# Edge counts of a graph network from one joint one-hot, with the ten first norms run inside the counting

## The chip, the cores and the metric

One core of a Trainium2 chip runs the whole program in one launch. The metric is the device time in microseconds (us) of that core; the lower, the better. TensorE (PE) multiplies matrices, VectorE (DVE), ScalarE (ACT) and GpSimd (POOL) work elementwise, and SyncE (SP) issues DMA transfers, as ACT and POOL can. Each engine executes its own instruction stream in order; the streams meet only in semaphores.

## The reference, cut to what matters

1250 nodes with 512 features, 21250 edges (`src`, `dst`, sorted by `dst`, every node with a loop). Four blocks of a transformer over the graph, then one relational layer:

```python
cond = silu(emb(node_vec) @ f_w1 + f_b1) @ f_w2 + f_b2
for i in range(4):
    y = layer_norm(x) * (1 + cond @ s1_w + s1_b) + (cond @ b1_w + b1_b)
    q, k, v = y @ wq + bq, y @ wk + bk, y @ wv + bv          # 4 heads of 128
    scores = einsum('ehd,ehd->eh', q[src], k[dst]) / sqrt(128)
    attn = segment_softmax(scores, src)                      # over the edges of each source
    x = x + segment_sum(attn * v[dst], src) @ wo + bo
    y = conditioned layer_norm(x);  x = x + relu(y @ m_w1 + m_b1) @ m_w2 + m_b2
x = layer_norm(x0 + x)
x = layer_norm(x + segment_sum(h_rel[type, src] * weight, dst) + h_bias)
```

The kernel computes attention densely: all 1250 x 1250 scores, to which it adds a bias of `sqrt(128) * ln(count)`, where `count[s, d]` is the number of edges from s to d, and a very large negative number where there is none. What stands below is about how these counts and the bias are made, and what is done around that.

## The kernel before, in words

The nodes are ten groups (here *tiles* or *windows*) of 125. `Lb` [125 partitions: source within its tile; 10 source tiles; 1250 targets] takes the bias.

**Up to the counting.** SP loads the edges, then 40 small pieces of condition weights into `wf` (L355 to L361), writes and reads back the least and largest target of each chunk of 128 edges (L363 to L370). DVE turns the edges into columns `ed` (L1087), computes the argument of the sine (L1093 to L1107), then the table of windows `tabc` (L1116 to L1153: first chunk, number of units of four chunks, a running sum), then the condition: exp, reciprocal (L1157), two small matmuls, `ct`. POOL splits `wf` into three bf16 parts `wsp` (L521 to L525) and `ct` into three parts `csp` (L528 to L532), and then gathers the 168 rows of relation coefficients (L534 to L547).

**SP's queue after that, in this order:** wait for `csp`, six transfers into `condS` (L381), all of `x` into `xs` (L384), ten copies of `x` into `x_dram` (L386), thirty writes of `wsp` into `stack_dram` (L392), a wait until all thirty have landed, the load of the first stack of condition weights (L396, semaphore `wo_in`), the weights of head 0.

**The counting** (L779 to L799 on PE, L1163 to L1195 on DVE, L617 to L625 on ACT). For each window w of 125 targets, for each unit of four chunks of 128 edges, DVE builds two one-hots per chunk: `OS` [128 edges, 1250 sources] (L1171) and `OD` [128 edges, 125 targets of this window] (L1172), and PE does ten matmuls of 125 columns, one per source tile, each with its own weight load. There are 5 units in each window, 200 chunks in all. PE is ahead or behind by at most four chunks (`oh_ready`, `oh_used`). Two sets of three PSUM banks alternate. While DVE makes the one-hots of window w+1, ACT does Relu(count - 1) and Ln(1 + ..) of window w (L623, L625); DVE then does the bias of window w in two passes (L1179, L1182).

**After the counting** DVE splits the weights of head 0 (L1232, L1234) and runs the first ten layer norms (`layer_norm`, `y_low`, L1256 to L1266): statistics on DVE, the root on ACT (L629), normalisation, scale and shift from PE's two matmuls of condition times stack (`cond_mm`, L803), four transposes (L812), copy on ACT (L605), low part on DVE (L1226). Then PE projects K and Q of head 0 (L858 to L860, 72 matmuls), and the loop over blocks and heads begins; DVE's first pass over scores is L1297.

Of the kernel before, what the change touches and what calls it, by code (L numbers as in the profile page):

```python
# [7 lines left out]
BF16 = mybir.dt.bfloat16  # L8
# [13 lines left out]
NEG = -1.0e30  # L22
PAD_DST = 2047
# [14 lines left out]
def graph_kernel(nc, A, out):  # L38
# [21 lines left out]
    CW, CU = NT, 4  # L60
# [15 lines left out]
    with ExitStack() as ctx:  # L76
# [88 lines left out]
        eps = small[:, 0:1]  # L165
        one, mone = small[:, 1:2], small[:, 2:3]
# [36 lines left out]
        FIRST_LN = [(ps_sc, ps_bi), ps_a]  # L203
# [4 lines left out]
        erow = KT[0:HALF, 0:4 * 2 * P].rearrange("p (a h r) -> p a h r", a=4, h=2)  # L208
        cmm = sb("cmm", [P, 2, 2])
# [33 lines left out]
        OD = work[:, CU * N // 2:CU * N // 2 + CU * P // 2].bitcast(BF16).rearrange("p (b n) -> p b n", b=CU)  # L243
# [28 lines left out]
        oh_ready oh_used cnt_done cnt_relu cnt_neg cnt_ln bias_done x_in memset_done  # L272
# [50 lines left out]
        def _(sp):  # L323
# [30 lines left out]
            sp.wait_ge(s["memset_done"], 2)  # L354
            for i in range(NB):  # L355
                for j, (w, b) in enumerate((("s1_w", "s1_b"), ("b1_w", "b1_b"), (None, "bo"), (None, "m_b2"),
                                            ("s2_w", "s2_b"), ("b2_w", "b2_b"))):
                    c = slice(j * D, (j + 1) * D)
                    if w:
                        load(wf[i * KS:i * KS + CD, c], A["L0_gnn_" + w][i], s["wf_in"])  # L360
                    load(wf[i * KS + CD:i * KS + KS, c], A["L0_gnn_" + b][i:i + 1], s["wf_in"])  # L361

# [52 lines left out]
            head_weights(0, 0, 0)  # L415
            with sp.Fori(0, NB) as i:
# [63 lines left out]
        def _(pool):  # L480
# [11 lines left out]
            ch(pool.memset(eps, 1e-5))  # L492
            ch(pool.memset(one, 1.0))
# [25 lines left out]

            pool.wait_ge(s["wf_in"], 16 * NB * 10)  # L520
            for a in range(3):  # L521
                ch(pool.tensor_copy(wsp[:, a], wf))
                if a < 2:
                    ch(pool.tensor_tensor(wf, wf, wsp[:, a], ALU.subtract))
            pool.sem_inc(s["wsp_ready"], 1)  # L525

            pool.wait_ge(s["ct_ready"], 1)
            for a in range(3):  # L528
                ch(pool.tensor_copy(csp[:, a], ct if a == 0 else cr))
                if a < 2:  # L530
                    ch(pool.tensor_tensor(cr, ct if a == 0 else cr, csp[:, a], ALU.subtract))
            pool.sem_inc(s["csp_ready"], 1)  # L532
# [60 lines left out]
        def counts(b):  # L593
            return bank(3 * b, 3)[0:TR, 0:NT * P].rearrange("p (t c) -> p t c", c=P)[:, :, 0:TR]
# [8 lines left out]
        def act_lnT(act, n, bk, dst):  # L603
            act.wait_ge(s["ln_t"], n + 1)
            act.activation(dst, ps_tt[bk][:, 0:KC * P].rearrange("p (k c) -> p k c", k=KC)[:, :, 0:TR],  # L605
                           ACT.Copy).then_inc(s["lnT_ready"], 1)

        @block.scalar
        def _(act):
            act.sem_inc(s["proj_ev"], 1)  # L610

            act.wait_ge(s["cond_emb"], 1)
            act.activation(emb, ph, ACT.Sin).then_inc(s["cond_emb"], 1)
            act.wait_ge(s["cond_h1"], 1)
            act.activation(ez, ps_s[0:CD, 0:N], ACT.Exp, bias=nb1, scale=-1.0).then_inc(s["cond_e"], 1)

            act.sem_inc(s["cnt_relu"], 2)  # L617
            with act.Fori(0, CW // 2) as wp:
                for b in range(2):
                    w = 2 * wp + b  # L620
                    act.wait_ge(s["cnt_done"], w + 1)
                    act.wait_ge(s["dve_cnt"], w + 1)
                    act.activation(lnt[:, b], counts(b), ACT.Relu, bias=mone[0:TR]).then_inc(s["cnt_relu"], 1)  # L623
                    act.wait_ge(s["cnt_relu"], w + 3)
                    act.activation(lnt[:, b], lnt[:, b], ACT.Ln, bias=one[0:TR]).then_inc(s["cnt_ln"], 1)  # L625

            for n in range(NT):
                act.wait_ge(s["stats"], n + 1)
                act.activation(sd[:, n % 4:n % 4 + 1], mv[:, n % 4, 1:2], ACT.Sqrt, bias=eps[0:TR]).then_inc(s["std"], 1)  # L629
                act_lnT(act, n, n % 2, yT_hi[:, :, n * TR:(n + 1) * TR])  # L630

            with act.Fori(0, NB) as i:
# [55 lines left out]
                for st in STEPS:  # L688
                    st = dict(st)
                    if "B" in st:  # L690
# [4 lines left out]
                        act_lnT(act, nb + n, (n + NT) % 2, y2T[:, :, (t % 2) * TR:(t % 2 + 1) * TR])  # L695
# [24 lines left out]
                    if "E" in st:  # L720
                        t = st["E"]
                        n = LNQ["D", t]
                        with act.If(i < NB - 1):
                            act_lnT(act, nb + n, (n + NT) % 2, yT_hi[:, :, t * TR:(t + 1) * TR])
# [24 lines left out]
        def _(pe):  # L749
# [13 lines left out]

            pe.wait_ge(s["cond_in"], 80)
            pe.wait_ge(s["cond_emb"], 2)
            pe.wait_ge(s["edge_cols"], 1)
            for c0, cn in CHUNKS:
                last = mm(ps_s[0:CD, c0:c0 + cn], fw1, emb[:, c0:c0 + cn])
            last.then_inc(s["cond_h1"], 1)

            pe.wait_ge(s["win_count"], 1)
# [732 lines left out]
```

## Time and profile before

| | |
|---|---|
| median of 3 runs | 2579.53 us (2577.85 to 2580.55) |
| the profiled execution | 2578.26 us |
| its span (first to last instruction) | 2576.5 us |
| PE busy | 2332.8 us (91%) |
| DVE, ACT, POOL busy | 48%, 29%, 17% |
| mean granted TensorE clock | 0.97 |

A line of the profile names the engine, the source line, the operation, output<-inputs, shapes and count; a time in brackets is how long the engine sat idle before it, and what released it. SPq is SP's queue of DMA issues.

### The profile page before, as it was taken

The page shows a single profiled execution, that of the slowest core. Times are in us where ns is not written, and L with a number is a line of the kernel's source. Part 1 is how long each engine was busy: PE and PEld are TensorE (multiplying, and loading weights), DVE is VectorE, ACT ScalarE, POOL GpSimd, SP SyncE. Part 2 cuts the span into 40 slices and gives each one's busy share as a digit, 9 for nine tenths or more (in the row PEclk, how much of TensorE's full clock was granted, in tenths as well). Part 3 has the DMA queues.
Part 4 walks back from the last instruction along what each step waited for, and adds up shares of the span by engine and source line. Part 5 has one row for each costly group of instructions (what it writes and reads, how often), then busy time and mean ns, then how long its engine had stood idle before and what let it go on. Part 6 is the DMA issues. An engine that isn't in the chain of part 4 may idle for free. (4 is left out here: it accounts for less than half of the span.)

```text
span 2576.5 us, 37883 instructions
## 1 busy us (share of the span) xinstructions
PE 2332.8 (91%) x12852; PEld 1800.0 (70%) x12853; DVE 1229.6 (48%) x2584; ACT 737.1 (29%) x1025; POOL 426.7 (17%) x494
## 2 busy tenths in 40 slices
PE   1877599999989999998999999899999959999998
PEld 0667388887658888755888876588886546666664
DVE  7877833334554333454443346444434544445442
ACT  0121144444114444311544431244443120010000
POOL 5555561000000000000000000000000035444440
PEclk9988699999999999999999999999999989999999
DMA  1211010003000000300000030000015144434441
GB/s 24 86 28 33 2 16 13 12 0 111 17 25 14 12 12 7 105 21 21 14 12 12 21 91 21 22 13 12 12 41 173 42 130 138 122 114 133 116 127 41
DMA packets 84558, 126.73 MB, mean 49 GB/s; under 512 B 20233, under 2 KB 45867, under 8 KB 84249
## 3 DMA queue, kind: packets, MB, share of 16 engines
q1 hardware_dynamic: 63033, 71.78, 9.3%
q0 software_dynamic: 21376, 53.14, 7.8%
q8 instruction: 73, 1.20, 0.2%
q14 instruction: 76, 0.62, 0.1%
HBM read 109.10 MB, written 18.08 MB: 49 GB/s over the span
## 5 line engine op out<-in xcount | busy, mean ns | idle before, releaser
L751 PE MATMUL ps<-hbuf 128*125 128x125 bf16 (+2 forms) x5200 | 718.7, 294 | 70.6 <-DVE hbuf L1172 31.6
L751 PEld LDWEIGHTS ps<-hbuf 128*125 128x125 bf16 (+2 forms) x5200 | 637.2, 178 | 182.7 <-issue 83.6
L1297 DVE CUSTOM_DVE_ANT_0 hbuf<-ps,arena 125x1250 f32<-125x1250 f32 x160 | 233.5, 1459 | 338.6 <-PE ps L751 338.6
L654 ACT ACTIVATE hbuf<-hbuf,small 125x1250 f32<-125x1250 f32 x160 | 214.2, 1339 | 347.2 <-DVE small L1302 347.2
L558 POOL CAST idx<-ed 128x5 int32 x40 | 7.8, 196 | 1712.2 <-DMA x_dram<-xs 1699.1
L751 PE MATMUL ps<-y_hi,w_hi 128*128 128x500 f32 (+1 forms) x576 | 214.0, 372 | 23.0 <-DVE y_lo L1226 22.4
L564 POOL DMA_INDIRECT hbuf<-x_dram,idx x200 | 193.5, 967 | 216.5 <-PE ps L751 178.4
L666 ACT ACTIVATE hbuf<-ps 125x1250 f32<-125x1250 f32 x160 | 194.6, 1216 | 45.3 <-PE ps L921 44.4
L751 PE MATMUL ps<-y_hi,w_lo 128*128 128x500 f32 (+1 forms) x576 | 206.0, 358 | 0.0
L751 PE MATMUL ps<-y_lo,w_hi 128*128 128x500 f32 (+1 forms) x576 | 205.9, 358 | 0.0
L921 PEld LDWEIGHTS ps<-ident,hbuf 125*125 125x125 f32 x1600 | 196.9, 188 | 6.7
L921 PE MATMUL ps<-ident,hbuf 125*125 125x125 f32 x1600 | 200.4, 272 | 0.0
L751 PE MATMUL ps<-arena,hbuf 128*125 128x512 f32 x384 | 180.4, 592 | 0.0
L540 POOL DMA_INDIRECT cfg<-in_L_gnn_w_comp,cfi x168 | 169.6, 1010 | 65.0 <-issue 47.8
L751 PE MATMUL ps<-hbuf,w 128*128 128x250 f32 x640 | 142.1, 380 | 12.2 <-ACT hbuf L605 12.1
L751 PEld LDWEIGHTS ps<-hbuf,w 128*128 128x128 f32 x640 | 120.7, 191 | 33.9 <-ACT hbuf L605 17.2
L751 PE MATMUL ps<-w,hbuf 128*125 128x512 f32 x320 | 143.9, 592 | 0.0
L751 PE MATMUL ps<-w,arena 128*125 128x512 f32 x320 | 143.9, 592 | 0.0
L1406 DVE TENSOR_TENSOR hbuf<-hbuf,ps 128x512 f32 x120 | 82.7, 689 | 123.9 <-PE ps L751 108.9
L751 PEld LDWEIGHTS ps<-y_hi,w_hi 128*128 128x128 f32 x576 | 110.9, 193 | 42.1 <-DVE y_lo L1226 23.5
L1272 DVE SCALAR_TENSOR_TENSOR qk_lo<-ps,bqk,qk_hi 128x500 fp32r<-128x500 f32 (+1 forms) x96 | 57.5, 645 | 172.6 <-ACT qk_hi L639 172.6
L751 PE MATMUL ps<-qk_lo,qk_hi 128*125 128x512 f32 (+1 forms) x480 | 130.7, 380 | 8.2 <-DVE qk_lo L1272 8.2
(180 smaller groups left out, 2733.8 us busy)
## 6 DMA issues: line engine op xcount, KB each, us to landing
xs<-x_dram SPq DMA_DIRECT2D x4, 2500.0 KB
x_dram<-xs SPq DMA_DIRECT2D x40, 250.0 KB
w<-in_L_gnn_m_w SPq DMA_DIRECT2D x8, 1024.0 KB, 6.6
arena<-in_L_gnn_bases SPq DMA_DIRECT2D x8, 1024.0 KB, 13.5
hbuf<-in_L_gnn_wq SPq DMA_DIRECT2D x16, 256.0 KB
hbuf<-in_L_gnn_wk SPq DMA_DIRECT2D x16, 256.0 KB
hbuf<-in_L_gnn_wv SPq DMA_DIRECT2D x16, 256.0 KB
w<-in_L_gnn_wo SPq DMA_DIRECT2D x4, 1024.0 KB
```

The source lines that it names most:

```text
L540: pool.indirect_dma_start(cfg[:, j, :], None, A["L1_gnn_w_comp"], bass.IndirectOffsetOnAxis(ap=cfi[:, j:j + 1], axis=0)).then_inc(s["cf_in ...
L558: pool.tensor_copy(idx[:, q % 2, :], ed[:, 0, ds(first + j, RG)]).then_inc(s["rg_idx"], 1)
L564: pool.indirect_dma_start(G[:, r, :], None, x1_dram, bass.IndirectOffsetOnAxis(ap=idx[:, q % 2, r:r + 1], axis=0)).then_inc(s["rg_in%d" % ...
L654: act.activation(S[0:TR, t % 2], S[0:TR, t % 2], ACT.Exp, bias=nmx[:, t:t + 1], scale=SCALE, accum_out=den[:, t:t + 1]).then_inc(s["exped" ...
L666: act.activation(PT[0:TR, q % 2, :, u * TR:(u + 1) * TR], ps_t3[0:TR, :, 0:TR], ACT.Copy).then_inc(s["pt_ready"], 1)
L751: return pe.matmul(o_, l_, r_, start=start, stop=stop)
L921: last = pe.transpose(ps_t3[0:TR, k, 0:TR], S[0:TR, t % 2, k * TR:(k + 1) * TR], ident[0:TR, 0:TR])
L1272: last = dve.scalar_tensor_tensor(qk_lo[:, m, c], src, bqk[:, m:m + 1], qk_hi[:, m, c].bitcast(F32), ALU.add, ALU.subtract)
L1297: dve.tensor_tensor_reduce(out=S[0:TR, t % 2], in0=ps_s[0:TR, 0:N], in1=Lb[:, t, :], scale=1.0, scalar=-3.0e38, op0=ALU.add, op1=ALU.max, ...
L1406: dve.tensor_tensor(to, to, bank(j % 4).rearrange("p (r n) -> p r n", n=WD), ALU.add).then_inc(s["rg_acc"], 1)
```

## The change

- **Joint one-hot.** Two keys per edge are made once: `erow_of`, the source within its tile, and `ekey` = 2048 x window + 125 x source tile + target within the window. For each chunk DVE makes `OS` [128, 1250] as (iota - ekey) == -2048 w, which marks source tile and target at once. `OA` [128, 125] marks the source within its tile. PE uses `OA` as weights and streams `OS`: three matmuls of 500, 500 and 250 columns instead of ten of 125.
- **Who builds `OA`.** ACT builds it for the first two chunks of each unit (two Abs, one Relu), in a hardware loop over the units; DVE builds the other two in one `tensor_tensor`.
- **Bias.** Counts start at -0.5. ACT does Relu, Ln and a scaling copy; DVE's bias is one pass instead of two: min(count x 2^101, that).
- **Order.** Windows are written out one after another. In each window w from 2 on, after its one-hots, DVE does the bias of w-1, the low part of tile w-3 and the whole first norm of tile w-2. ACT does, after the `OA` of window w, the copy of tile w-3, the three passes over the counts of w-1 and the root of tile w-2. PE does the transposes of tile w-3 before the matmuls of window w, and the condition matmuls of tile w-2 behind them. The condition's chain of exp, reciprocal and matmuls stands in windows 0 and 1. Four of the six projection pieces of K and Q are issued among the last norms.
- **Splits.** `wsp` and `csp` are split by ACT (casts) and DVE (subtractions) instead of POOL. ACT issues the 40 loads of `wf`; DVE computes the table of windows before the sine's argument.
- **SP.** `x` is no longer loaded whole; three buffers `xt` are loaded tile by tile. `condS` and the first three `xt` are queued behind the thirty writes to `stack_dram`.

The core of the diff:

```diff
 SP
-            sp.wait_ge(s["csp_ready"], 1)
-            for g, a in enumerate(COND_PART):
-                sp.dma_start(condS[g * KS:(g + 1) * KS, :], csp[:, a, :]).then_inc(s["condS_in"], 16)
             sp.wait_ge(s["wsp_ready"], 1)
-            sp.dma_start(xs, x_r).then_inc(s["x_in"], 16)
...
+            sp.wait_ge(s["csp_ready"], 1)
+            for g, a in enumerate(COND_PART):
+                sp.dma_start(condS[g * KS:(g + 1) * KS, :], csp[:, a, :]).then_inc(s["condS_in"], 16)
+            for t in range(3):
+                sp.dma_start(xt[:, t], x_r[:, t, :]).then_inc(s["xt_in%d" % t], 16)
             sp.wait_ge(s["wstack_out"], 16 * len(WEIGHT_PART) * (NB + 1))
             sp.dma_start(stack[0:KK, 4:6, :], stack_dram[:, 0:2, :]).then_inc(s["wo_in"], 16)
...
 ACT
+            def src_onehots(w):
...
+                with act.Fori(0, nu) as k_:
+                    act.wait_ge(s["a_ready"], u0 + k_ + 1)
+                    for j in range(CA):
+                        c = nc.s_assert_within(first + CU * k_ + j, 0, CHP - 1)
+                        act.activation(AD[:, j, 0:TR], iota16[:, 0:TR], ACT.Abs, bias=enegr[:, ds(c, 1)]
+                                       ).then_inc(s["a_abs"], 1)
+                    act.wait_ge(s["a_abs"], CA * u0 + CA * k_ + CA)
+                    act.wait_ge(s["oh_used"], CU * u0 + CU * k_ + CA)
+                    act.activation(OA[:, 0:CA, 0:TR], AD[:, 0:CA, 0:TR], ACT.Relu, bias=one, scale=-1.0
+                                   ).then_inc(s["a_ready"], 1)
...
+            for w in range(CW):
+                src_onehots(w)
...
+                if w >= 3:
+                    first_lnT(w - 3)
+                if w >= 2:
+                    log_counts(w - 1)
+                    first_std(w - 2)
...
 PE
+            def first_cond(n):
+                if n == 0:
+                    pe.wait_ge(s["condS_in"], 16 * len(COND_PART))
+                    pe.wait_ge(s["wo_in"], 16)
+                else:
+                    pe.wait_ge(s["y_low"], n)
+                cond_mm(n, n, 4, (bank(6), bank(7)))
...
+                        for b in range(3):
+                            tn = min(4, NT - 4 * b)
+                            last = mm(bank(b0 + b)[0:TR].rearrange("p (t c) -> p t c", c=P)[:, 0:tn, 0:TR],
+                                      OA[:, j, 0:TR],
+                                      OS[:, j, 4 * b * TR:(4 * b + tn) * TR].rearrange("p (t c) -> p t c", c=TR),
+                                      False, False)
...
+                if w >= 2:
+                    first_cond(w - 2)
...
 DVE
-                        dve.tensor_scalar(OS[:, j, :], iota16[:, 0:N], ed[:, 0, ds(c, 1)], None, ALU.is_equal)
-                        dve.tensor_scalar(OD[:, j, 0:TR], iota16[:, ds(w * TR, TR)], ed[:, 1, ds(c, 1)], None,
+                        dve.tensor_scalar(OS[:, j, :], iota16[:, 0:N], ekey[:, ds(c, 1)], -WSTEP * w, ALU.subtract,
                                           ALU.is_equal).then_inc(s["oh_ready"], 1)
...
+            for w in range(CW):
+                onehots(w)
...
+                if w >= 2:
+                    bias(w - 1)
+                    if w >= 3:
+                        first_low(w - 3)
+                    first_norm(w - 2)
+                if w == 4:
+                    dve.wait_ge(s["wo_in"], 16)
+                    split_qk(0)
+                    split_v(0)
+            bias(CW - 1)
+            for n in range(CW - 2, NT):
+                first_low(n - 1)
+                first_norm(n)
+            first_low(NT - 1)
```

## Rows read from the trace of the kernel before

**Rows 1.** The page: its span, and the granted TensorE clock in 40 slices.
```profile
span 2576.5 us, 37883 instructions
...
PEclk9988699999999999999999999999999989999999
```
**Rows 2.** Windows view: busy time and instructions by engine, granted clock, DMA share, GB/s.
```profile
0.00:70.50 70.50, 10.30 (x24) 2.72 (x25) 48.25 (x57) 6.39 (x5) 34.63 (x40) 1.00 0.12 22
70.50:275.80 205.30, 160.64 (x2060) 147.29 (x2060) 168.71 (x420) 39.23 (x30) 117.34 (x126) 0.87 0.18 46
275.80:323.20 47.40, 19.55 (x61) 11.16 (x61) 37.66 (x74) 7.81 (x20) 28.22 (x34) 0.50 0.06 2
323.20:339.70 16.50, 16.50 (x72) 13.99 (x73) 2.50 (x4) 2.28 (x4) 10.67 (x13) 0.81 0.07 4
```
**Rows 3.** Timeline of SP's queue: start, duration, issue, destination<-source.
```profile
22.49 0.79 SPq L365 DMA_DIRECT2D chunk_dram<-cmm  x2
29.19 0.83 SPq L369 DMA_DIRECT2D hbuf<-chunk_dram  x2
...
83.99 34.09 SPq L386 DMA_DIRECT2D x_dram<-in_x  x10
118.13 93.34 SPq L392 DMA_DIRECT2D stack_dram<-w  x30
231.16 0.28 SPq L396 DMA_DIRECT2D stack<-stack_dram  x1
```
**Rows 4.** Windows view of the transfers behind the issues of rows 3.
```profile
84.00:114.00 30.00, 25.11 (x354) 22.76 (x353) 24.61 (x70) 7.85 (x6) 14.37 (x16) 0.95 0.37 103
114.00:122.00 8.00, 8.00 (x111) 8.00 (x110) 6.92 (x21) 0.00 (x0) 4.68 (x6) 0.77 0.83 275
122.00:229.00 107.00, 83.84 (x1101) 77.44 (x1100) 85.59 (x225) 19.61 (x15) 59.08 (x64) 0.86 0.11 28
```
**Rows 5.** Timeline of DVE: chunk maxima, and the table of windows.
```profile
11.58 0.41 DVE L1084 TENSOR_REDUCE cmm<-hbuf 84x2 f32<-84x256 f32 x1
...
37.85 0.14 DVE L1116 CAST tc_<-tci 10x1 f32<-10x1 int32 x1 [0.15 <-DVE w L1107]
...
38.38 5.10 DVE L1119 TENSOR_SCALAR hbuf<-hbuf,tc_ 10x168 f32<-10x168 f32 x1
...
43.52 2.85 DVE L1120 SCALAR_TENSOR_TENSOR hbuf<-hbuf,tc_ 10x168 f32<-10x168 f32 x1
...
52.64 0.13 DVE L1152 CAST tci<-ps 10x1 int32<-10x1 f32 x1
```
**Rows 6.** Groups by line and shape, 0 to 345 us: busy, mean ns, idle before.
```profile
L1171 DVE TENSOR_SCALAR hbuf<-iota,ed 128x1250 bf16<-128x1250 f16 x200 | 111.0, 555 | 36.6 <-issue 30.2 <-PE ps L751 5.7
...
L625 ACT ACTIVATE hbuf<-hbuf,small 125x1250 f32<-125x1250 f32 x10 | 13.4, 1337 | 0.2
L623 ACT ACTIVATE hbuf<-ps,small 125x1250 f32<-125x1250 f32 x10 | 13.0, 1302 | 189.5 <-PE ps L751 189.5
...
L1182 DVE SCALAR_TENSOR_TENSOR arena<-hbuf,arena 125x1250 f32 x8 | 11.7, 1462 | 0.8
...
L1157 DVE RECIPROCAL arena<-arena 16x1250 f32<-16x1250 f32 x1 | 8.0, 7954 | 0.0
...
L1234 DVE TENSOR_TENSOR w_lo<-hbuf,w_hi 128x1024 fp32r<-128x1024 f32 x1 | 1.2, 1225 | 0.0
```
**Rows 7.** Timeline of one window's start, on DVE and on PE.
```profile
174.25 0.55 DVE L1171 TENSOR_SCALAR hbuf<-iota,ed 128x1250 bf16<-128x1250 f16 x1 [3.29 <-issue]
...
175.01 13.81 PE L751 MATMUL ps<-hbuf 128*125 128x125 bf16 x200 [3.79 <-DVE hbuf L1172]
```
**Rows 8.** Timeline of PE, two matmuls of 500 columns in the projection.
```profile
329.46 0.39 PE L751 MATMUL ps<-y_hi,w_hi 128*128 128x500 f32 x1
329.69 0.39 PE L751 MATMUL ps<-y_lo,w_hi 128*128 128x500 f32 x1
```
**Rows 9.** Groups of ACT over the whole span: table loads of the heads' exp.
```profile
L654 ACT ACT_TABLE_LOAD x12 | 15.4, 1283 | 0.2
```

More of the change, by code:

```diff
@@ L517, in _ @@
             pool.sem_inc(s["iotas"], 1)
[L520 to L532, printed above, removed]
             pool.wait_ge(s["edge_cols"], 1)
@@ new lines, in _ @@
+            act.wait_ge(s["wf_in"], 16 * NB * 10)
+            act.wait_ge(s["iotas"], 1)
+            for a in range(3):
+                if a:
+                    act.wait_ge(s["wsp_sub"], a)
+                act.activation(wsp[:, a], wf, ACT.Copy).then_inc(s["wsp_cast"], 1)
+            act.wait_ge(s["wsp_cast"], 3)
+            act.sem_inc(s["wsp_ready"], 1)
+            def src_onehots(w):
+                first = entry(act, w, FIRST, CH)
+                u0 = entry(act, w, UNITS_BEFORE)
+                nu = entry(act, w, UNITS)
+                with act.Fori(0, nu) as k_:
[8 more added lines that the diff above has]
+                                   ).then_inc(s["a_ready"], 1)
@@ new lines, in log_counts @@
+            def log_counts(w):
+                b = w % 2
+                act.wait_ge(s["cnt_done"], w + 1)
+                act.wait_ge(s["dve_cnt"], w + 1)
+                act.activation(lnt[:, b], counts(w), ACT.Relu, bias=mhalf[0:TR]).then_inc(s["cnt_relu"], 1)
+                act.wait_ge(s["cnt_relu"], w + 3)
+                act.activation(lnt[:, b], lnt[:, b], ACT.Ln, bias=one[0:TR]).then_inc(s["cnt_log"], 1)
+                act.wait_ge(s["cnt_log"], w + 1)
+                act.activation(lnt[:, b], lnt[:, b], ACT.Copy, scale=1.0 / SCALE).then_inc(s["cnt_ln"], 1)
@@ new lines, in _ @@
+            for w in range(CW):
+                src_onehots(w)
+                if w == 0:
+                    act.wait_ge(s["cond_h1"], 1)
+                    act.activation(ez, ps_t[0:CD, 0:N], ACT.Exp, bias=nb1, scale=-1.0).then_inc(s["cond_e"], 1)
+                    log_counts(0)
+                if w == 1:
+                    act.wait_ge(s["ct_ready"], 1)
+                    for a in range(3):
+                        if a:
+                            act.wait_ge(s["csp_sub"], a)
+                        act.activation(csp[:, a], ct if a == 0 else cr, ACT.Copy).then_inc(s["csp_cast"], 1)
+                    act.wait_ge(s["csp_cast"], 3)
+                    act.sem_inc(s["csp_ready"], 1)
+                if w >= 3:
[3 more added lines that the diff above has]
+                    first_std(w - 2)
@@ L632, in _ @@
+            log_counts(CW - 1)
+            for n in range(CW - 3, NT):
+                first_lnT(n)
+                if n + 1 < NT:
+                    first_std(n + 1)
             with act.Fori(0, NB) as i:
@@ L1192, in _, with layer_norm @@
-            onehots(CW - 1)
-            for b in range(2):
-                bias(CW - 2 + b, b)
-            dve.sem_inc(s["bias_done"], 1)
-            def layer_norm(n, r, t, c, add=None, banks=None):
-                scale, shift = banks or (ps_sc, ps_bi)
-                x_ = xs[:, t, :]
+                dve.scalar_tensor_tensor(Lb[:, :, w * TR:(w + 1) * TR], counts(w), BIG, lnt[:, w % 2],
+                                         ALU.mult, ALU.min).then_inc(s["dve_cnt"], 1)
+            def layer_norm(n, r, t, c, add=None, banks=(ps_sc, ps_bi), bufs=None):
+                scale, shift = banks
+                xnb_, ybuf_, x_ = bufs or (xnb, ybuf, xs[:, t, :])
```

348 lines of the change are left out of this document (189 added, 159 removed).

## The prediction

> **What bounds the kernel now.** The page first: the span is 2576.5 us and the TensorE clock is at full speed almost everywhere except in slices 3 to 6 of 40 (tenths 8, 8, 6, 6), between about 130 and 390 us [rows 1]. The change touches only what stands before the first pass over scores, so the windows view of that part comes next [rows 2]: a preparation of 70.5 us in which PE is busy 10 us; the counting, 205.3 us for ten windows, 20.5 us each; ten first norms, 47.4 us with PE at half clock (0.50, 1.2 of 2.4 GHz); the projection of K and Q, 16.5 us. The heads start at 339.7. All else is the same program, so the new time is the old one plus the shift of that start. These stretches follow each other, DVE and PE alternating; no transfer is waited for. That is what must be looked at: SP writes the stack of condition weights at 118 to 211 us and can load it back only at 231 [rows 3], 45 us before the norms want it at 275.8. The transfer that looks free is long: 107 us at 28 GB/s, DMA share 0.11 [rows 4].
>
> **When the norms can now begin.** In the new order PE's condition matmuls of tile 0 stand behind window 2 and wait for `condS` and for `wo_in`; DVE waits for them in the middle of the norm of tile 0, and the one-hots of window 3 are queued behind that on DVE, so everything is. The date of `wo_in` is a chain:
> - The chunk maxima are ready at 12.0 [rows 5]. Their write no longer waits behind 40 loads; write to read-back took 29.19 - 22.49 = 6.7 us [rows 3], and the read-back is taken as long: 25.4.
> - The table of windows took 37.85 to 52.77, 14.9 us, of which two passes over 168 elements took 5.10 and 2.85 [rows 5] while POOL was splitting; with POOL out of it they are taken as 0.3 each: 7.6 us, done at 33.
> - The split of 3072 columns: a subtraction costs 1.225 us per 1024 [rows 6], 3.4 with one fixed part; a cast by ACT, from 1.337 per 1250, 3.2. The first cast is hidden behind the table; 2 x 3.4 + 2 x 3.2 = 13.2. `wsp` is ready at 46.5, as it was before within a microsecond, but SP no longer waits for `csp` (it started at 80). ACT issuing the 40 loads has about 7 us of slack; no row shows ACT issuing, and at twice SP's pace it would still just fit.
> - Then, in queue order: ten copies 8 us, thirty writes 107 us [rows 4], and newly behind them `condS` (255 KB at the same 28 GB/s, 9 to 10 us), three tiles of `x` (0.75 MB at the 103 GB/s of 84 to 114 us, 7 us), the load itself 3 us. 46.5 + 8 + 107 + 10 + 7 + 3 = 182 (165 if the last two do not queue, 190 if the copies take 16).
> The norm of tile 0 then ends at 185: two matmuls at half clock 1.1, scale 0.7, shift 0.7.
>
> The trace gives 0.11 of 16 engines to the thirty writes [rows 4]. The Trainium skill (DMA: Bandwidth & Descriptors, "Why a DMA increments its semaphore by 16 and not by 1") says that a DMA uses the largest number of engines up to 16 that divides the slowest dimension on both sides; a write of 17 rows would use one, and so would the six of `condS`, in line behind it. By that rule nothing in this change makes the transfer quicker, and `condS` does queue; the trace agrees with its share.
>
> When does PE get there? The sine's argument ends at 53, window 0 runs from 61 to 74 on DVE, then exp, the reciprocal 7.95 [rows 6], product and bias to 86, window 1 with its condition matmuls to 105, `ct` and its split to 113, window 2 to 128, the bias of window 1 at 135, the norm at 139. So 185 - 139 = 46 us of all engines waiting.
>
> **One window from 3 to 9, counted from the end of the norm before it.**
> - 2.6 us: register loads and loop entry 2.0 (3.29 with the looped form [rows 7]; bounds 1.3 and 3.3), one one-hot 0.55. PE's four transposes and fills go beside.
> - Chunks. PE needs 1250 columns: 500 take 0.23 [rows 8], so 0.575 at full clock and 1.06 at half. A mean clock of 0.87 over 205 us [rows 2] is half clock in 26% of it, 5.3 us per window; the new pauses are longer, so I keep 6.5 us from the norm's end: 3.7 chunks. DVE needs one pass of 0.555 [rows 6] per chunk less overlap, and a quarter of a 250-element pass: 0.54, at most 0.64. ACT: twelve table loads stand at the heads' exp, three in each block, one per trip of the loop over heads although only that exp runs in it [rows 9]. The new loop over units is such a loop: load 1.28, two Abs 0.38 each, a Relu 0.5, semaphores and registers 0.5, together 3.05 per four chunks, 0.76 per chunk, the slowest of the three. ACT's last Relu follows the fourteenth chunk: 6.5 + 10.3 x 0.76 + 0.5 = 14.8.
> - 5.9 us: only then, in ACT's order, come the copy of a tile 0.6, and Relu 1.30, table load 1.28, Ln 1.34 [rows 6, 9], scaling 1.35 for the window before. DVE, done with its one-hots at about 16, waits for this until 20.7. Before, the same passes ran beside the next one-hots.
> - 5.8 us: bias 1.46 [rows 6], low part 0.7, norm 3.6 (47.4 less 3.1 for the weight splits, over ten, is 4.4 for both [rows 2]).
> Sum 26.5 us per window with one norm in it, against 20.5 + 4.4 = 24.9 before. The single weight load and the one-pass bias are real savings (1.5 us of DVE bias), but the matmul columns are unchanged and DVE's two passes were already only 13.81 / 20 = 0.69 per chunk [rows 7]. Seven windows: 185.5. The splits of head 0's weights in window 4: 3.
>
> The page "ScalarE: Activation LUTs" of the Trainium skill ("Table sets: the hidden batching unit") says that cheap functions such as relu and abs are in every set, so that no load would be needed for them. The rows show a load per trip for a function already loaded, and so I go by them; by the page's rule a window would be 1.9 us shorter and the time 13 us lower.
>
> **Tail.** After the norm of tile 7: the counts of window 9 on ACT and the bias until +4.6, low part, norm 8 until +9; its transposes stand behind a projection piece (12 x 0.23 = 2.8, at half clock 5.5) and a copy, so the low part of 8 ends at +12.6, norm 9 at +16.3; two pieces and transposes to +23, the two last pieces of 250 columns 2.8, evacuation 1.8: 28.
>
> **Sum.** 185 + 185.5 + 3 + 28 = 401.5 for the start of the heads, against 339.7: +62 us. The profiled execution took 2578.26 (span and 1.8 around it): 2640; the median of three was 1.3 above it: **2641 us**, slower by 2.4%. Everything from 185 us on costs in full, as nothing else is in flight; what the preparation gains before it (first one-hots at 54 instead of 70.5) goes into the wait.
>
> **Rivals.**
> - *The stack is there in time* (the faster side). Place: PE's wait behind window 2. If the writes move like other transfers, 2.7 MB at 103 GB/s instead of 28, `wo_in` comes at about 95, and the norm of tile 0 ends at 139. With 26.5 per window that is still +16 (2597); it turns to faster once a window is below 24.2, and at the low end of my bounds (no table loads, no lost clock, 1.3 for the entry: 22.2) the heads start at 326: 2566. For: many writes of x went at 275 GB/s. Against: the very same thirty writes are in the trace at 28.
> - *ACT's loop is dearer*: 4.0 us per trip instead of 3.05 makes 1.0 per chunk, +2.5 per window, 2659. For: an own-semaphore wait and register-addressed biases in it, neither of which the trace prices. Against: at half clock PE is slower still and hides part.
> - *DVE loses its fast pass*: the new pass has two operations, a register column and a constant. No row shows such a pass on these types; at the pace of L1182's 1.46 a window grows by about 15 us, 2750 us; at half its present speed by 4, 2668. Against: nothing in types or shape changes.
> - *The change does what it says*: norms cost nothing in the counting, 47 us off, 2532. It needs DVE to be idle for 4.4 us per window; before, it was busy 169 of 205 us, and the norm sits in series with the one-hots.
>
> **Chances.** Forecast 0.70 (own range 2615 to 2665), dearer ACT loop 0.13, slow DVE pass 0.05, stack in time 0.09 (of it 0.04 faster), no cost of the norms 0.03. The range that leaves 2 in 10 out is 2606 to 2672: below, wo_in at 165 with 25 us per window gives 2612; above, 190 with 29 gives 2667. What a measurement here can tell is 0.2%, 5 us: faster 0.06, same 0.03, slower 0.91.
>
> **What would show it.** Right: in the new windows view a stretch of 40 us or more with no matmul before 185 us; the load of the stack issued at about 165 and landed past 175; the waits view with DVE's scale pass of tile 0 on PE; about 50 table loads at the Abs; DVE idle 4 to 5 us for the scaling copy before each bias; windows 26 us apart; granted clock below 0.87 in the counting. The mechanism is wrong if `wo_in` lands before window 2 ends, if ACT's loop shows no loads, or if the heads start before 350.

## The result, and the profile after

Four runs of the changed kernel have a median of 2623.92 us (2623.12 to 2628.01), four of the kernel before on the same chip 2579.11 (2577.85 to 2580.55). The ratio is 1.0179, 95% interval 1.0166 to 1.0192: slower by 1.8%. The forecast was 2641, range 2606 to 2672. The sign, the place and the main cause held; one step of the forecast, a table load in every trip of ACT's loop, did not, and the forecast was 17 us too long.

The page of the kernel after, its span and one of its groups (line, engine, operation, tiles, count, busy time and mean ns, idle time before it and what ended it):

```profile
span 2621.3 us, 35626 instructions
...
L813 PE MATMUL ps<-stack,condS 102*125 102x512 bf16 x240 | 76.2, 399 | 92.2 <-DMA stack<-stack_dram 51.1
```

The span is 44.8 us longer than in [rows 1], with 2257 fewer instructions. The group of the condition matmuls holds the cause already: 51.1 us of idle PE ended by one transfer. The windows view, stretches chosen at the events of the timeline (columns as in [rows 2]):

```profile
70.50:133.00 62.50, 40.79 (x167) 21.96 (x165) 45.49 (x67) 29.41 (x46) 37.23 (x39) 0.81 0.11 28
133.00:184.00 51.00, 1.08 (x2) 0.29 (x2) 2.97 (x6) 2.18 (x6) 24.32 (x30) 0.51 0.22 57
184.00:357.00 173.00, 121.16 (x504) 69.33 (x504) 122.08 (x235) 92.61 (x151) 97.84 (x111) 0.82 0.09 13
357.00:384.20 27.20, 18.99 (x89) 15.16 (x89) 11.66 (x22) 10.50 (x16) 0.00 (x0) 0.84 0.00 1
```

Read it downwards. From 133 to 184 us PE does two matmuls and DVE six instructions. From 184 to 357 seven windows run, each with a norm in it, 24.7 us each (24.1 without the 4.6 us that window 4's weight splits add; from 23.3 to 25.5). At 384.2 the heads start, against 339.7 in [rows 2]: 44.5 us later, and that is the whole change of the span. SP's queue, in the order of [rows 3], and the instruction of PE that waits for its end:

```profile
47.07 6.26 SPq L384 DMA_DIRECT2D x_dram<-in_x  x10
53.37 89.16 SPq L390 DMA_DIRECT2D stack_dram<-w  x30
142.58 19.06 SPq L394 DMA_DIRECT2D condS<-arena  x6
161.68 6.06 SPq L396 DMA_DIRECT2D arena<-in_x  x3
167.78 2.98 SPq L399 DMA_DIRECT2D stack<-stack_dram  x1
...
181.36 1.08 PE L813 MATMUL ps<-stack,condS 102*125 102x512 bf16 x2 [51.07 <-DMA stack<-stack_dram]
```

In the waits view (the engine's line, what it waited for, us in total, times, the longest), DVE's wait in the same stretch:

```profile
DVE small L1287 <- DMA arena<-in_x: 43.8, 1, 43.8
```

The thirty writes of 17 rows take 89 us of the queue here, 93 in [rows 3]; `condS`, also in 17-row pieces, takes 19 behind them. (These are times of issuing; what a transfer moves can land later.) The load of the stack is issued at 167.78 and ends PE's wait 13.6 us later, at 181.36.

The end of window 4, on DVE, ACT and PE (start, duration, what it is, idle time before it and what ended it):

```profile
220.01 0.51 ACT L642 ACTIVATE hbuf<-hbuf,small 128x250 bf16<-128x250 f16 x1 [0.99 <-PE ps L813]
...
220.89 1.29 ACT L650 ACTIVATE hbuf<-ps,small 125x1250 f32<-125x1250 f32 x1
222.09 1.22 DVE L1271 TENSOR_SCALAR hbuf<-iota,hbuf 128x1250 bf16<-128x1250 f16 x2
222.20 1.28 ACT L652 ACT_TABLE_LOAD   x1
223.50 1.34 ACT L652 ACTIVATE hbuf<-hbuf,small 125x1250 f32<-125x1250 f32 x1
224.87 1.24 ACT L654 ACTIVATE hbuf<-hbuf 125x1250 f32<-125x1250 f32 x1
226.14 1.46 DVE L1277 SCALAR_TENSOR_TENSOR arena<-ps,hbuf 125x1250 f32<-125x1250 f32 x1 [2.83 <-ACT hbuf L654]
```

DVE's last one-hots end at 223.3; then it waits 2.83 us for ACT's third pass over the counts. The groups of 0 to 384 us, by line and shape, give the paces:

```profile
L638 ACT ACTIVATE hbuf<-iota,hbuf 128x125 f16<-128x125 f16 x100 | 35.2, 395 | 30.9 <-issue 17.8 <-ACT hbuf L642 12.9
L642 ACT ACTIVATE hbuf<-hbuf,small 128x250 bf16<-128x250 f16 x50 | 25.3, 506 | 74.2 <-PE ps L813 72.5 <-ACT hbuf L638 1.7
L652 ACT ACT_TABLE_LOAD x9 | 11.5, 1283 | 0.2
L664 ACT ACT_TABLE_LOAD x9 | 11.5, 1283 | 0.2
...
L1271 DVE TENSOR_SCALAR hbuf<-iota,hbuf 128x1250 bf16<-128x1250 f16 x200 | 105.0, 566 | 31.0 <-issue 19.1 <-PE ps L813 11.0
L1266 DVE TENSOR_TENSOR hbuf<-iota,hbuf 128x250 bf16<-128x250 f16 x50 | 21.2, 423 | 13.4 <-PE ps L813 11.1 <-issue 0.5
```

No load stands at the Abs (L638) or the Relu (L642): ten windows have nine loads at Ln (L652) and nine at Sqrt (L664). ACT's Relu waited 72.5 us in sum for PE, so ACT does not set the pace of the loop. Four chunks cost DVE 4 x 0.566 + 0.423 = 2.69 us less overlap (the line-by-line timeline has 2.5).

### The profile page after: what moved, and what is told of

The parts are those of the page before. It is cut to its first block and busy times, and to the rows that moved or that the text cites. A ratio compares the mean times of both kernels' runs of the same rounds, so it can differ in the third digit from the quotient of the medians.

```text
span 2621.3 us, 35626 instructions
## 1 busy us (share of the span) xinstructions
PE 2322.2 (89%) x11452; PEld 1740.0 (66%) x11452; DVE 1189.8 (45%) x2435; ACT 831.4 (32%) x1199; POOL 406.0 (15%) x487
## 5 line engine op out<-in xcount | busy, mean ns | idle before, releaser
L813 PE MATMUL ps<-hbuf 125*128 125x250 f32 (+2 forms) x3800 | 708.2, 334 | 58.6 <-DMA hbuf<-x_dram,idx 24.4
L813 PEld LDWEIGHTS ps<-hbuf 125*128 125x128 f32 (+2 forms) x3800 | 576.3, 185 | 221.5 <-issue 130.4
L535 POOL DMA_INDIRECT cfg<-in_L_gnn_w_comp,cfi x168 | 176.2, 1049 | 64.8 <-issue 47.6
L813 PE MATMUL ps<-stack,condS 102*125 102x512 bf16 x240 | 76.2, 399 | 92.2 <-DMA stack<-stack_dram 51.1
```

The source lines that it names most:

```text
L535: pool.indirect_dma_start(cfg[:, j, :], None, A["L1_gnn_w_comp"], bass.IndirectOffsetOnAxis(ap=cfi[:, j:j + 1], axis=0)).then_inc(s["cf_in ...
L813: return pe.matmul(o_, l_, r_, start=start, stop=stop)
```

## The experiments

Times are medians; each ratio is against the kernel before, run on the same chip. "QK" below is the first pass over scores on DVE, which the profile has at 342.05 us before, 386.37 after.

**1. The writes in 16 rows and one row (the changed kernel).** Theory A: the 46 us are the stack's 17-row writes and nothing else.

```diff
-sp.dma_start(stack_dram[g * KS:(g + 1) * KS, ...], wsp[ii * KS:(ii + 1) * KS, ...])
+for r0, rn in ((0, 16), (16, 1)):
+    sp.dma_start(stack_dram[g * KS + r0:g * KS + r0 + rn, ...], wsp[ii * KS + r0:ii * KS + r0 + rn, ...])
```

Expected: 

> The changed kernel, with each of the thirty writes to stack_dram cut in two, 16 rows and 1 row. Theory A (the loss is the wait for the stack, and a write of 17 rows is slow because of its row count): the 16-row writes take most of the 107 us away, the stack lands at about 132 us, behind condS, instead of 181, the norm of tile 0 ends at about 138 instead of 184, nothing else changes: 46 us less, 2578 us, within 5 us of the kernel before. Theory B (the wait only covers other work, and the longer windows are the loss): at most 10 us less, 2614 or more. Theory C (a write costs a fixed time each, whatever its rows): sixty writes are no quicker than thirty, 2624 or more, and the stack lands no earlier.

Measured: 2577.19 us, ratio 0.9995 (0.9986 to 1.0005). SP's queue in this kernel:

```profile
53.29 21.05 SPq L391 DMA_DIRECT2D stack_dram<-w  x60
...
120.50 2.09 SPq L400 DMA_DIRECT2D stack<-stack_dram  x1
```

The stretch of the sixty writes in the windows view, and then PE's wait for the stack:

```profile
53.50:74.50 21.00, 18.49 (x69) 9.36 (x70) 13.08 (x28) 9.81 (x18) 12.86 (x15) 1.00 0.76 180
```

```profile
PE ps L814 <- DMA stack<-stack_dram: 2.9, 1, 2.9
```

The DMA view splits that share by queue (packets, MB, share of the 16 engines). SP's queue in the kernel before, 122 to 211 us, and then here, 53.5 to 74.5 us:

```profile
q1 hardware_dynamic: 445, 2.34, 6.3%
```

```profile
q1 hardware_dynamic: 1118, 3.72, 72.3%
```

Twice as many writes of the same bytes take 21 us instead of 89, at 180 GB/s and a DMA share of 0.76, against 28 GB/s and 0.11 in [rows 4]. Of that 0.11 the 17-row writes have 6.3%, as much as one engine of sixteen always busy; POOL's gathers have the other 4.8%. `condS`, in its 17-row pieces as before, now takes 3.78 us of the queue instead of 19, so most of its 19 was the backlog of the writes. A fixed cost per write (theory C) is out. The wait falls from 51.1 to 2.9 us, and the time by 46.7. So the wait for the stack is the whole loss, and without it the change is worth nothing either way.

**2. Only six writes ahead.** The load that the first norms need reads rows written by six of the thirty writes. Here those six go first, and the other 24 follow in fours behind the loads of the later `x` tiles (the weight splits move to window 9, since they overwrite the writes' source).

```diff
-for g, b in enumerate(WEIGHT_PART):
-    for i in range(NB + 1): ... all thirty ...
+for g, b in enumerate(WEIGHT_PART): stack_write(g, b, 0, "wfirst_out")
...
 sp.dma_start(xt[:, t % 3], x_r[:, t, :])
+for g, b, i in rest[4 * (t - 3):4 * (t - 2)]: stack_write(g, b, i, "wstack_out")
```

Expected: 

> The changed kernel, with the 17-row writes as they are, but only the six that hold the first stack ahead of condS and the load; the other 24 follow in fours behind the loads of tiles 3 to 8 of x, and the splits of head 0's weights move from window 4 to window 9, since they overwrite what is being written out. Theory A: wo_in comes at about 132 us as with spread writes, through the order alone, and the time is 2578 us (2573 to 2588; the 24 writes share their engine with the loads of x). Theory B: 2614 or more. Theory C, a fixed time for each write: the same 2578 as theory A, so that with e1_spread at 2624 it would be C.

Measured: 2573.56 us, ratio 0.9982 (0.9972 to 0.9992): at the low edge of what was expected, and faster than before by 0.2%. Six writes take 6.49 us of the queue, and the first norm's transposes stand at 136.51, as in experiment 1 (136.41). The same wait is gone by another road, with the slow form of the writes kept.

**3. The control: the same split of the writes in the kernel before.**

Expected: 

> The kernel before the change, with each of its 30 17-row writes of the weight stack split into 16 rows and one row. Theory A (the writes cost the changed kernel its 46 us only because the first norms now stand inside the counting; before the change their 93 us lay beside the counting and nothing waited): same time, 2579 (2575 to 2582), although the writes end some 65 us earlier. Rival (the slow writes also cost the kernel before something, through its other DMAs): 2560 or less.

Measured: 2578.94 us, ratio 1.0003 (0.9993 to 1.0013). Its queue:

```profile
117.65 20.69 SPq L393 DMA_DIRECT2D stack_dram<-w  x60
140.13 0.28 SPq L397 DMA_DIRECT2D stack<-stack_dram  x1
```

The stack is loaded at 140 instead of 231 us [rows 3], and nothing is gained. Before the change the slow transfer cost nothing; the change moved its user from 276 to 130 us, where PE's wait begins (181.36 - 51.07), and so gave it a price.

**4. The passes over the counts ahead of the next one-hots.** DVE's waits for ACT's third pass (26.2 us in nine windows) look like the next thing to remove.

```diff
 for w in range(CW):
+    if w >= 2:
+        log_counts(w - 1)
     src_onehots(w)
...
-        log_counts(w - 1)
         first_std(w - 2)
```

Expected: 

> The changed kernel, with ACT's three passes over the counts of window w-1 put ahead of its one-hots of window w instead of behind them; the wait for the stack stays. Theory A: DVE's wait for the scaling copy before each bias (26.2 us in nine waits) goes, and PE's first matmul of each window waits for ACT a little longer (under 1 us): windows of 24.3 us become 21 to 22, seven of them give 15 to 23 us, 2602 to 2609 us, with the stack still landing at 181. Rival (the passes only move: PE then waits for ACT's first half of OA as long as DVE waited before): 2620 to 2626 us.

Measured: 2614.66 us, ratio 1.014 (1.0123 to 1.0157), between the two theories. A window's start in this kernel:

```profile
205.78 1.25 ACT L654 ACTIVATE hbuf<-hbuf 125x1250 f32<-125x1250 f32 x1
206.22 1.00 DVE L1272 TENSOR_SCALAR hbuf<-iota,hbuf 128x1250 bf16<-128x1250 f16 x2 [1.96 <-issue]
...
209.01 0.51 ACT L642 ACTIVATE hbuf<-hbuf,small 128x250 bf16<-128x250 f16 x1 [0.17 <-ACT hbuf L638]
...
209.57 2.78 PE L814 MATMUL ps<-hbuf 128*125 128x500 bf16 x7 [3.77 <-ACT hbuf L642]
...
211.04 0.55 DVE L1272 TENSOR_SCALAR hbuf<-iota,hbuf 128x1250 bf16<-128x1250 f16 x1 [2.56 <-PE ps L814]
```

DVE has its one-hots, but PE waits 3.77 us for ACT's half of them, which now stand behind the passes; DVE then waits 2.56 for PE. The wait has changed engine and kept most of its length. Of the 9.3 us gained, 6.3 lie in the seven windows: 3.4 in the first (20.66 us instead of 24.04), whose passes now run during the wait for the stack, and 3.4 in the one with the weight splits (24.92 instead of 28.36). The other five together are half a us longer.

**5. Both: writes split, passes early.** If the two gains were independent they would add.

Expected: 

> Both: 16 and 1 row writes, and ACT's passes over the counts ahead of the one-hots. Theory A: the two gains stand in different places and add: 46 plus 18 plus 2 for window 2, 2556 to 2562 us, faster than the kernel before by 0.7 to 0.9%. Rival (PE or another engine becomes the bound once both waits go): 2570 or more.

Measured: 2574.60 us, ratio 0.9987 (0.9977 to 0.9996): a miss of theory A by 12 us or more. The windows are 23.9 us apart (transposes at 140.55 and, seven windows on, at 308.03), with window 4's weight splits in it, against 24.9 in experiment 1 (136.41 to 310.85). So seven windows gain 7.0 us, 4.6 of them the splits, which now lie under a wait, and the norm of tile 0 ends 4.1 us later: 2.8 us are left, and the medians differ by 2.6. PE's waits for ACT's Relu sum to 37.9 us in seven places from 120 us on. Apart from the splits, moving ACT's passes as a block mainly chooses who waits for them.

**6. The norm as cover for the passes.** Taken apart, the window's end has 4.2 us of DVE work (the low part and the norm, 227.52 to 231.68 in the changed kernel) that needs nothing of these passes, only the Sqrt. So the statistics of a tile are taken one window early, ACT does its Sqrt first and the passes behind it, and DVE does the norm first and the bias behind it. The passes and the bias of the last window move in the same way, which experiment 8 takes back. On top of experiment 2:

```diff
 def first_norm(n):
-    ... statistics and norm of tile n ...
+    layer_norm(n, ..., stats=False)
+    norm_stats(n + 1)
...
-    bias(w - 1); first_low(w - 3); first_norm(w - 2)     # DVE
+    first_low(w - 3); first_norm(w - 2); bias(w - 1)
...
-    log_counts(w - 1); first_std(w - 2)                  # ACT
+    first_std(w - 2); log_counts(w - 1)
```

Expected: 

> The version with six stack writes ahead (2573.6) and, in each window's end, VectorE's statistics of the next tile taken one window early, ScalarE's Sqrt ahead of its three passes over the counts, and VectorE's norm ahead of its bias pass: the 3.7 us of norm work then covers ScalarE's passes. Theory A (the 3.2 us that VectorE waits for ScalarE's last pass in each window are on the path): 2.4 us less in each of eight windows: 2554 (2549 to 2561). Rival (as when the passes were put ahead of the next window's one-hots, ScalarE holds TensorE's first matmul of the next window instead): 2568 or more.

Measured: 2558.39 us (2555.66 to 2562.88), ratio 0.9919 (0.9903 to 0.9936). A window's end in this kernel:

```profile
289.92 0.69 DVE L1314 SCALAR_TENSOR_TENSOR arena<-ps,arena 125x512 f32<-125x512 f32 x1 [0.80 <-PE ps L820]
...
291.42 1.25 ACT L660 ACTIVATE hbuf<-hbuf 125x1250 f32<-125x1250 f32 x1
...
292.70 1.46 DVE L1284 SCALAR_TENSOR_TENSOR arena<-ps,hbuf 125x1250 f32<-125x1250 f32 x1 [0.43 <-ACT hbuf L660]
```

The norm and ACT's passes now lie beside each other; the bias waits 0.43 us instead of some 3. Seven windows take 151.45 us (139.94 to 291.39), 170.73 in experiment 2: 2.75 each. Of these 19 us the first norm, ending 3.4 later, gives some back, and what follows the last window 5.3 more (there from the last window's transposes to QK it is 34.5 us instead of 29.2), as the last bias now stands behind a norm and PE's first key piece waits for it: 10.6 us are left, and the profiled spans differ by 10.2 (2571.3 and 2561.1). The medians differ by 15.2; the profiled execution (2562.88) was the longest of the four, and two others took 2555.7.

**7. The reordering alone, with the stack late as in the change.**

Expected: 

> The changed kernel with that reordering alone, its stack writes as they are. Theory A: the stack still lands at 181 us, and each of the windows behind it is 2.4 us shorter: 2624 - 19 = 2605 (2600 to 2611). Rival (ScalarE holds TensorE instead): 2618 or more.

Measured: 2611.99 us, ratio 1.0126 (1.0109 to 1.0143): 12 us less than the changed kernel where 19 were expected, 1 us outside the range. The windows give what was said: 185.40 to 340.75 is 155.35 us for seven, 17.7 less than 173.05. The first of them ends 1.4 us later, and the stretch behind the last is 34.7 us instead of 29.3, for this:

```profile
348.96 1.46 DVE L1278 SCALAR_TENSOR_TENSOR arena<-ps,hbuf 125x1250 f32<-125x1250 f32 x1 [1.53 <-ACT hbuf L654]
...
350.56 0.76 PE L814 MATMUL ps<-y_hi,w_hi 128*128 128x500 f32 x1 [5.59 <-DVE arena L1278]
```

PE waits 5.59 us for the last bias, which stands behind norm, Sqrt and a table load. -17.7 + 1.4 + 5.4 = -10.9 at QK in the profiles; the spans differ by 8.9 (2621.3 and 2612.4), as 2 us come back behind QK, whose cause is open. The expectation had left the tail out.

**8. That tail mended.** On experiment 6: ACT's last passes ahead of the Sqrt of tile 8 (the Ln table is still there, a load less), DVE's last bias ahead of that norm.

```diff
 first_lnT(n)
+if n == CW - 3: log_counts(CW - 1)
 if n + 1 < NT: first_std(n + 1)
-if n == CW - 3: log_counts(CW - 1)
...
 first_low(n - 1)
+if n == CW - 2: bias(CW - 1)
 first_norm(n)
-if n == CW - 2: bias(CW - 1)
```

Expected: 

> The reordered version with six writes ahead (2558.4), and in what follows the last window ScalarE's passes over its counts ahead of the Sqrt of tile 8, VectorE's last bias pass ahead of that tile's norm. Theory A (TensorE's first key piece waits there for the last bias pass at 302.65, and a table load of 1.28 and a Sqrt of 0.29 us stand ahead of it on ScalarE): the bias pass ends at about 299.1, 3 us earlier: 2555.5 (2553 to 2557). Rival (the norms of the last tiles set the end of this stretch, and they come no earlier): 2558 to 2560.

Measured: 2551.34 us (2549.16 to 2554.82), ratio 0.9899 (0.9882 to 0.9915): 7 us less, where 3 were expected, and below the expected range. The tail gives 3.7 (30.8 us instead of 34.5). The profiles differ besides in what the edit does not touch, at another granted clock: seven windows of 20.75 us instead of 21.6, and a norm of tile 0 that ends 2.6 us earlier. The stretch from 160 to 200 us, first here and then in experiment 6:

```profile
160.00:200.00 40.00, 32.79 (x144) 18.34 (x144) 32.99 (x66) 26.05 (x43) 20.96 (x25) 0.91 0.12 31
```

```profile
160.00:200.00 40.00, 31.11 (x128) 18.12 (x129) 30.73 (x60) 22.84 (x41) 22.30 (x26) 0.83 0.13 32
```

In the one PE got 144 matmuls done at a mean clock of 0.91, in the other 128 at 0.83. Why the same windows are granted more in one is not settled, and the edit need not be the reason: the four runs of experiment 6 itself lie 7 us apart, from 2562.88 at a mean clock of 0.974 (the profiled one) to 2555.66 at 0.976. Against its two runs at 2555.7 experiment 8 gains 4.4 us, near the 3.7 of the tail.

**9. DVE's register reads under its wait.** Besides 8: DVE reads the next window's table entries in the middle of the norm, where it waits for PE, instead of at the window's head.

```diff
+if between: nxt.append(between())          # entries(w + 1)
 dve.wait_ge(s["dve_ln"], 5 * n + 3)
 dve.wait_ge(s["cond_ps"], n + 1)
```

Expected: 

> The same, and VectorE reads the next window's three table entries into registers in the middle of the norm, where it waits 0.8 us for TensorE, instead of at the head of the next window. Theory A (the 1.1 us between the bias pass and the first one-hot of a window is this reading, and it is on the path): 0.8 us less in each of eight windows, 6 us: 2549 (2546 to 2552). Rival (TensorE's own reading and its fill matmuls, or ScalarE's half of the one-hots, set when the first matmul of a window starts): within 2 us of the version without it.

Measured: 2547.51 us (2545.35 to 2548.88), ratio 0.9879 (0.9863 to 0.9896): 3.8 us less than experiment 8, where A had 6 and the rival at most 2. That the time lies in A's range is luck, as the range was reckoned from 2555.5 for experiment 8, which came out at 2551.34. A window's start:

```profile
178.47 1.43 DVE L1285 SCALAR_TENSOR_TENSOR arena<-ps,hbuf 125x1250 f32<-125x1250 f32 x1
...
179.82 1.11 DVE L1279 TENSOR_SCALAR hbuf<-iota,hbuf 128x1250 bf16<-128x1250 f16 x2
...
180.05 1.51 PE L820 MATMUL ps<-small 128*125 128x512 bf16 x3 [1.28 <-DVE arena L1285]
...
181.35 4.81 PE L820 MATMUL ps<-hbuf 128*125 128x500 bf16 x18
```

DVE's one-hot follows its bias at once, where a gap of 1.09 us stood in experiment 6. But PE may fill the banks only when the bias has read them, and its three fills put the first chunk at 181.35, 1.5 us behind that one-hot's start: the rival's limit is next. The profiles give the reading little: the seven windows take 144.25 us (135.43 to 279.68) against 145.26 in experiment 8, 0.14 each where A had 0.8, at clocks of 0.88 and 0.89; another 1.9 us lie before the norm of tile 0 ends. So A's cause is not shown, and where the 3.8 us come from is open.

This is the fastest version: 1.2% faster than the kernel before, 2.9% than the change as made.

**10. The price of the load that was not there.** The forecast had charged ACT 1.28 us of table load per trip. Here each trip of ACT's loop in the changed kernel carries an Abs of 1250 elements into scratch, of that length.

```diff
+act.activation(scr[:, 0:N], iota16[:, 0:N], ACT.Abs).then_inc(s["a_abs"], 1)
```

Expected: 

> The changed kernel with one more ScalarE Abs of 1250 elements into scratch in each trip of the counting loop, about 1.25 us, in the place of the table load of 1.28 us that the prediction had charged per trip and the trace doesn't show. Theory A (this load is what the prediction was too long by): ScalarE's trip becomes 0.69+0.17+1.25+0.51+0.35 = 3.0 us against VectorE's 2.5, so +0.5 us on 35 to 50 trips: 2641 to 2649, near the forecast of 2641. Rival (the forecast was too long for another reason, and ScalarE has room for it): 2624 to 2630.

Measured: 2633.95 us, ratio 1.0214 (1.0197 to 1.0231): 10 us more than the changed kernel, between the theories. The timeline of one window, ACT's Relu at the end of its second, third and fourth trip:

```profile
215.28 0.51 ACT L644 ACTIVATE hbuf<-hbuf,small 128x250 bf16<-128x250 f16 x1 [0.46 <-PE ps L815]
...
218.21 0.51 ACT L644 ACTIVATE hbuf<-hbuf,small 128x250 bf16<-128x250 f16 x1 [0.17 <-ACT hbuf L641]
...
221.13 0.51 ACT L644 ACTIVATE hbuf<-hbuf,small 128x250 bf16<-128x250 f16 x1 [0.17 <-ACT hbuf L641]
```

From the third trip on ACT sets the pace, at 2.92 us (218.21 to 221.13) against DVE's 2.5; the second trip still waits for PE, which starts a window slowly. So a window grows by 1.09 us (180.68 / 7 = 25.81 against 24.72), not by 5 x 0.5.

**11. When a loop loads a table on every trip.** A Sqrt of one element per partition in each trip.

```diff
+act.activation(scr[:, 0:1], one, ACT.Sqrt).then_inc(s["a_abs"], 1)
```

Expected: 

> The changed kernel with a Sqrt of one element per partition, into scratch, in each trip of ScalarE's counting loop. Theory A (a load stands in the trip only where the set in use on entering the loop is not the one that the body needs, as in the loop over heads, 12 loads for 12 trips): windows 0 to 2 are entered behind a Sin or Ln and load on each trip, some 15 loads, which lie ahead of the wait for the stack; windows 3 to 9 are entered behind the norm's Sqrt and load nothing: 2624 to 2628. Rival (a load on every trip of every window, as the prediction had it): 50 loads and 2634 or more, as with the 1.25 us Abs.

Measured: 2622.46 us, ratio 1.0172 (1.0155 to 1.0189): near A's 2624 to 2628, but 1.5 us below it and below the changed kernel. Most of the loads lie under the wait for the stack: PE waits 36.6 us for it instead of 51.1, and the stack comes 2 us earlier (179.38 instead of 181.36). The groups of table loads at the loop's lines in 50 to 400 us, and the timeline of the first of them:

```profile
L639 ACT ACT_TABLE_LOAD x10 | 12.8, 1283 | 7.4 <-issue 5.0 <-ACT hbuf L644 2.4
L641 ACT ACT_TABLE_LOAD x10 | 12.8, 1283 | 0.2
```

```profile
60.09 1.28 ACT L641 ACT_TABLE_LOAD   x1
...
62.56 1.28 ACT L639 ACT_TABLE_LOAD   x1 [0.30 <-ACT hbuf L644]
```

Twenty loads, not the fifteen of theory A, and not fifty: two per trip (one at the Sqrt, one at the Abs that follows it round the loop) in windows 0 and 1, none in windows 2 to 9 (the last at 112.9 us). Window 2 had been expected to load, since a Copy and not a Sqrt stands between it and window 1; but the Sqrt table is still in use there. So the windows differ by the table in use on entering the loop: behind Sin and behind Ln they load, behind Sqrt they do not. No run changed that table alone, so the rule fits all ten windows but was not tested by itself.

The kernel before has a second case, which the forecast passed over. Its counting loop on ACT has five trips of Relu, Ln, Relu, Ln, entered behind the condition's exp; its loads in the view of [rows 6]:

```profile
L623 ACT ACT_TABLE_LOAD x5 | 6.4, 1283 | 0.1
L625 ACT ACT_TABLE_LOAD x5 | 6.4, 1283 | 0.1
```

Two loads per trip again, one at a Relu (L623) and one at a Ln (L625), and none at the second pair. In both cases a body that needs a table of its own loads at its head and again where it needs that table; the new loop's body, Abs and Relu alone, loads nothing.

## Why the prediction was right, and where it missed

- **The wait for the stack** was the forecast's main term, and it held by its own chain: `wsp` ready for SP at 47.07 (46.5 forecast), the load issued at 167.78 (about 165) and ending PE's wait at 181.36 (182), the norm of tile 0 at 184.03 (185). That the date came out within 1 us is partly luck: inside the chain three terms were off and cancelled, the copies and writes came to 95.5 us of queue where 115 were taken, `condS` to 19 where 9 to 10 were, and the stack's own load to 13.6 from issue to PE where 3 was. 51 us of idle PE answer to the forecast's 46 us of all engines; experiment 1 takes away exactly this and 46.7 us go.
- **The Trainium skill's rule on the writes** (DMA: Bandwidth & Descriptors, "Why a DMA increments its semaphore by 16 and not by 1"), that 17 rows leave one engine while 16 rows can use all, speaks for the 28 GB/s; here the trace agrees, with SP's queue at 6.3% of the sixteen engines, and with 180 GB/s once the 17 rows are 16 and one. The forecast read the whole 0.11 as the writes' share, but 4.8% of it belong to POOL's gathers.
- **Who waits:** the forecast had DVE's scale pass of tile 0 waiting for PE. DVE stopped earlier, at the statistics of tile 0 (43.8 us), as the `x` tile stood in SP's queue behind the writes too. It then waited 4.6 us for PE; the date did not move by it.
- **The missed step is "The new loop over units is such a loop", the table load per trip.** There was none (L638, L642). The prediction itself had named this as a sign that its mechanism is wrong ("if ACT's loop shows no loads"), and about 50 loads at the Abs as a sign that it is right. So its account of a window was wrong, though its account of the wait was not. In the forecast this load made ACT the slowest engine of the loop, at 0.76 us per chunk; in the run DVE sets the pace, at 0.63. In the window read above, counted from the end of the norm before it (208.0, just ahead of its transposes at 208.07), ACT's last Relu ended at +12.5, forecast +14.8; the rest agreed, 5.6 us for the passes up to the bias (5.9) and 5.6 for bias and norm (5.8). 23.7 us in all against 26.5, and over seven windows, with splits, 173.05 against 188.5: 15.5 of the 17 us. The start of the stretch (1.0) and the tail (27.1 against 28) hold the rest. Without the load the forecast's own sum gives 13 us less, 2628, 4 above what was measured.
- **Why the step was wrong:** [rows 9] show twelve loads at the heads' exp, one per trip, and the forecast took the cause to be the loop. Experiment 11 shows that the loop alone is not the cause: the same body loads in windows 0 and 1 and not in windows 2 to 9, and what differs is the table in use at the loop's entry. The heads' loop fits this, as it is entered behind a norm's Sqrt and its body needs exp's table, but it was not varied; the new loop's body has only Abs and Relu and asks for no table. The Trainium skill's page ScalarE: Activation LUTs ("Table sets: the hidden batching unit") says that such cheap functions are in every set; the forecast gave its result (13 us lower), and here the trace agrees with it, with no load in fifty trips. An Abs or Relu can still carry a load where its loop's body also needs another table, as in experiment 11 and in the counting loop before.
- **The size of that step** was too dear as well: 1.9 us per window in the forecast, 1.09 on the chip when an Abs of 1.25 us was put in its place (experiment 10), as the first trips of a window are paced by PE.
- **Held besides:** the clock of the windows, 0.82, below 0.87; DVE's pace per chunk, 0.63 us (0.54 to 0.64 forecast). DVE does wait for the scaling pass in each window, but 2.9 us on average and at most 3.3, where 4 to 5 were forecast.
- **The rivals:** "the stack is there in time" was worked out at +16 us (2597; the same terms add up to 2595); experiment 1 made it so and found no change (0.9986 to 1.0005), since the windows are shorter than its 26.5. Its own turning point, 24.2 us per window, is where the chip has them (24.1). "Norms cost nothing" was 47 us off the time before; with the writes and the passes reordered (experiments 2 and 6 to 9) 30.5 us can be had (2577.99 on that chip to 2547.51). The slow DVE pass did not show: 566 ns for the new pass, 555 for the old [rows 6].

## What to carry to other kernels

When work is pulled forward, date every transfer it reads before counting its engine time: a transfer that ran free for 107 us becomes the bound the moment its user moves ahead of it, and shortening it earlier had been worth nothing. When an engine waits for another's block of passes, moving the block mostly moves the wait; find work on the waiting engine that needs none of it, and let that be the cover. A rate or a count read from one loop (a load per trip) belongs to that loop until the reason for it is known.

## What the runs showed of the hardware

- One row more than 16 costs a small write most of its speed: thirty writes of 17 rows 89 us at 6.3% of the sixteen engines, sixty of 16 and 1 rows 21 us at 72.3%, same bytes.
- A loop with Abs, Sqrt and Relu in its body, entered behind Sin or Ln, loaded twice per trip, at the Sqrt and again at the Abs that follows it round the loop: two loads of 1.283 us per trip in windows 0 and 1 of experiment 11, none in windows 2 to 9 with the same body, entered behind Sqrt. The kernel before did so too, at a Relu and a Ln, ten loads in five trips.
- The granted clock of an untouched stretch can differ between the profiled executions of two builds, 0.83 and 0.91 in the same 40 us, and the four executions of one build lay up to 7 us apart at mean clocks of 0.974 to 0.976; a difference of a few us between two such versions needs more than one profile behind it.
